# Weight splits moved into cross attention, GpSimd's norm ahead of its scatters, and reordered last rounds of self attention

### What does this kernel compute?

```python
x = x + cross_attention(layernorm(x), ctx, ctx, W_Q, W_K, W_V, W_O)   # x (128, 32, 256), ctx (128, 257, 256), 16 heads of 64
x = x + self_attention(layernorm(x), Wq, bq, Wk, bk, Wv, bv, Wf, bf)  # 16 heads of 16, ALiBi bias
xt = x.reshape(4096, 256)
probs = softmax(xt @ w_router); top1 = argmax(probs); gate = probs[top1]
pos = cumsum(onehot(top1)) - 1; accepted = pos < 160
slot = where(accepted, top1 * 160 + pos, none)
buf = zeros.at[slot].set(xt)
y = (silu(buf @ w_gate) * (buf @ w_up)) @ w_down                      # for each expert
out = xt + where(accepted, y[slot] * gate, 0)
```

### What does the change do?

1. `prepare` no longer splits the key weights. Of the query weights VectorE splits one half there (head pairs 0 to 3), ScalarE rounds both halves. The rest is done at the head of cross attention: ScalarE rounds the key weights in two halves, GpSimd takes their low parts, VectorE the low part of the second half of the query weights. The context tile of the first batch is split after the first four query tiles instead of before them. One `keep_busy` matmul call in `prepare` is left out.
2. In each round of self attention GpSimd computes slots, then the second norm's factor, then scatters; before, the norm came after the scatters.
3. In round 15 the turn of the attention output, its copy, the output projection and the residual of group 15 go ahead of work on group 14, and `keep_busy` calls are moved.

```diff
+def q_half(w, n):
+    return w.rearrange("p (c n) -> p c n", c=KC)[:, :, n * NP // 2 * P:(n + 1) * NP // 2 * P]
...
 # prepare, ScalarE
             act.wait_ge(wq_in, 16)
-            nc.scalar.activation(wq[:, 0, :], wq_raw[:, 1, :], ACT.Copy, scale=DK ** -0.5).then_inc(high, 1)
+            nc.scalar.activation(q_half(wq[:, 0, :], 0), q_half(wq_raw[:, 1, :], 0), ACT.Copy, scale=DK ** -0.5).then_inc(high, 1)
             act.wait_ge(x_turned, 1)
             nc.scalar.activation(xnt[:, 0], x_ps[:, :], ACT.Copy).then_inc(high, 1)
-            act.wait_ge(wk_in, 16)
-            nc.scalar.activation(wkt[:, 0, :, :].rearrange("p a d -> p (a d)"), wkt_raw[:, 1, :], ACT.Copy).then_inc(high, 1)
+            nc.scalar.activation(q_half(wq[:, 0, :], 1), q_half(wq_raw[:, 1, :], 1), ACT.Copy, scale=DK ** -0.5)
...
 # prepare, VectorE
-            dve.scalar_tensor_tensor(out=wq[:, 1, :], in0=wq_raw[:, 1, :], scalar=DK ** -0.5, in1=fp(wq[:, 0, :]),
-                                     op0=ALU.mult, op1=ALU.subtract)
+            dve.scalar_tensor_tensor(out=q_half(wq[:, 1, :], 0), in0=q_half(wq_raw[:, 1, :], 0), scalar=DK ** -0.5,
+                                     in1=q_half(fp(wq[:, 0, :]), 0), op0=ALU.mult, op1=ALU.subtract)
...
-            dve.wait_ge(high, 3)
-            dve.tensor_tensor(wkt[:, 1, :, :].rearrange("p a d -> p (a d)"), wkt_raw[:, 1, :],
-                              fp(wkt[:, 0, :, :]).rearrange("p a d -> p (a d)"), ALU.subtract)
...
 # prepare, TensorE
-            keep_busy(pe, unread, ident, 2)
+            keep_busy(pe, unread, ident, 1)
...
 # cross attention, GpSimd
+            for n in range(2):
+                pairs = slice(n * NP // 2, (n + 1) * NP // 2)
+                pool.wait_ge(wk_hi, n + 1)
+                pool.tensor_tensor(wkt[:, 1, pairs, :], wkt_raw[:, 1, n * NP // 2 * D:(n + 1) * NP // 2 * D].rearrange("p (a d) -> p a d", d=D),
+                                   fp(wkt[:, 0, pairs, :]), ALU.subtract).then_inc(w_split, 1)
             subtract(0, 0)
             subtract(0, 1)
...
 # cross attention, VectorE, between(None, 0)
+                if g is None:
+                    dve.scalar_tensor_tensor(out=q_half(wq[:, 1, :], 1), in0=q_half(wq_raw[:, 1, :], 1), scalar=DK ** -0.5,
+                                             in1=q_half(fp(wq[:, 0, :]), 1), op0=ALU.mult, op1=ALU.subtract).then_inc(wq_split, 1)
...
 # cross attention, TensorE
+                    if g is None and j % QS == 0:
+                        pe.wait_ge(w_split, j // QS + 1)
                     if n is not None:
                         q_to_context(n, j)
                         q_to_context(n, j + 1)
+                        if g is None and j == 0:
+                            pe.wait_ge(wq_split, 1)
...
 # self attention, GpSimd
                 if 0 <= r - 2 < G:
                     slots(r - 2)
-                    scatter(r - 2)
                 if 0 <= r < G:
                     rstd_2(r)
+                if 0 <= r - 2 < G:
+                    scatter(r - 2)
...
 # self attention, ScalarE
+                if r == G - 1:
+                    copy_ot(r)
                 if 0 <= r - 1 < G:
                     copy_xt2(r - 1)
                 if 1 <= r + 2 < G:
                     norm_1(r + 2)
-                if 0 <= r < G:
+                if 0 <= r < G - 1:
                     copy_ot(r)
...
 # self attention, VectorE
+                if r == G - 1:
+                    residual(r)
                 if 0 <= r - 1 < G:
                     choose(r - 1)
-                if 0 <= r < G:
+                if 0 <= r < G - 1:
                     residual(r)
...
 # self attention, TensorE
+                if r == G:
+                    keep_busy(pe, q_b, ident, 2)
                 if r == G + 1:
                     keep_busy(pe, q_b, ident, 1)
                 if 0 <= r - 2 < G:
                     count(r - 2)
-                if r == G:
-                    keep_busy(pe, q_b, ident, 4)
...
                     mix(r, 0)
                     mix(r, 1)
+                if r == G - 1:
+                    keep_busy(pe, q_b, ident, 2)
+                    turn_o(r)
                 if 0 <= r - 1 < G:
                     turn_2(r - 1)
+                if r == G - 1:
+                    out_project(r)
                 if 0 <= r + 1 < G:
                     scores(r + 1)
-                if 0 <= r < G:
+                if 0 <= r < G - 1:
                     turn_o(r)
...
-                if 0 <= r < G:
+                if 0 <= r < G - 1:
                     out_project(r)
```

More of the change, by code:

```diff
@@ L62, in keep_busy, with prepare @@
         pe.matmul(out[:, :], ident[:, :], ident[:, :].unsqueeze(1).broadcast_to([P, 4, P]), start=True, stop=True)
-def prepare(nc, ins, wq, wq_raw, wkt, wkt_raw, wv, wo, wo_raw, cxt, xnt, craw, clast, traw, half, eps, minus, ident, empty, c_in, l_in, t_in, late_in):
+def prepare(nc, ins, wq, wq_raw, wkt, wkt_raw, wv, wo, wo_raw, cxt, xnt, craw, clast, traw, half, eps, minus, ident, empty, c_in, l_in, t_in, wk_in, late_in):
     with ExitStack() as ctx:
@@ L81, in prepare @@
         const_in, x_ld = sem("const_in"), sem("x_ld")
-        wq_in, wk_in = sem("wq_in"), sem("wk_in")
+        wq_in = sem("wq_in")
         high = sem("prepare_high")
-        half_set, aggregated = sem("half_set"), sem("aggregated")
-        moments, rstd_done = sem("moments"), sem("rstd_done")
+        half_set, moments = sem("half_set"), sem("moments")
         xn_done, x_turned = sem("xn_done"), sem("x_turned")
@@ L114, in _ @@
             pool.wait_ge(half_set, 1)
-            pool.wait_ge(moments, 1)
-            pool.tensor_tensor(rstd[:, :, :], mean_var[:, :, 1:2], half[:, :, :], ALU.pow).then_inc(rstd_done, 1)
+            pool.wait_ge(moments, 2)
+            pool.tensor_tensor(rstd[:, :, :], mean_var[:, :, 1:2], half[:, :, :], ALU.pow).then_inc(half_set, 1)
         @block.scalar
@@ L136, in _ @@
                 op = dve.bn_aggr(mean_var[:, c, :], stats[:, c, :])
-            op.then_inc(aggregated, 1)
-            dve.wait_ge(aggregated, 1)
+            op.then_inc(moments, 1)
+            dve.wait_ge(moments, 1)
             dve.tensor_scalar(mean_var[:, :, 1], mean_var[:, :, 1], EPS, None, ALU.add).then_inc(moments, 1)
-            dve.wait_ge(rstd_done, 1)
+            dve.wait_ge(half_set, 2)
             for c in range(KC):
@@ L162, in _, with cross_attention @@
             mm.then_inc(x_turned, 1)
-            keep_busy(pe, unread, ident, 2)
-def cross_attention(nc, ins, wq, wq_raw, wkt, wkt_raw, wv, wo, wo_raw, cxt, xnt, craw, clast, traw, half, eps, minus, ident, empty, c_in, l_in, t_in, late_in, scratch, own):
+            keep_busy(pe, unread, ident, 1)
+def cross_attention(nc, ins, wq, wq_raw, wkt, wkt_raw, wv, wo, wo_raw, cxt, xnt, craw, clast, traw, half, eps, minus, ident, empty, c_in, l_in, t_in, wk_in, late_in, scratch, own):
     with ExitStack() as ctx:
@@ L271, in cross_attention @@
             sem(n) for n in ("aggregated1", "moments1", "rstd_done1", "shift_done", "xn_done1", "xt_hi"))
-        wo_split = sem("wo_split")
+        w_split = sem("w_split")
+        wk_hi, wq_split = sem("wk_hi"), sem("wq_split")
         passed, passed_sp = sem("passed1"), sem("passed_sp")
@@ L428, in _ @@
             pool.wait_ge(late_in, 16 * 3)
-            pool.tensor_copy(wo[:, 0, :], wo_raw[:, 1, :]).then_inc(wo_split, 1)
-            pool.wait_ge(wo_split, 1)
-            pool.tensor_tensor(wo[:, 1, :], wo_raw[:, 1, :], fp(wo[:, 0, :]), ALU.subtract).then_inc(wo_split, 1)
+            pool.tensor_copy(wo[:, 0, :], wo_raw[:, 1, :]).then_inc(w_split, 1)
+            pool.wait_ge(w_split, 3)
+            pool.tensor_tensor(wo[:, 1, :], wo_raw[:, 1, :], fp(wo[:, 0, :]), ALU.subtract).then_inc(w_split, 1)
             with pool.Fori(0, G - 1) as g:
@@ L506, in batches, with k_high @@
                         norm_next(g)
+            def k_high(n):
+                act.wait_ge(wk_in, 16)
+                nc.scalar.activation(wkt[:, 0, n * NP // 2:(n + 1) * NP // 2, :].rearrange("p a d -> p (a d)"),
+                                     wkt_raw[:, 1, n * NP // 2 * D:(n + 1) * NP // 2 * D], ACT.Copy).then_inc(wk_hi, 1)
             def between(g, n):
-                if n is not None:
-                    ct_high(n, 0)
-                if g is not None:
+                if g is None:
+                    k_high(0)
+                else:
+                    if n is not None:
+                        ct_high(n, 0)
                     p_high(g, GB - 1)
@@ L517, in between @@
                     u_take(g, GB - 1)
+                else:
+                    k_high(1)
                 if n is not None:
@@ L647, in between @@
             def between(g, n):
-                if n is not None:
-                    ct_low(n, 0)
-                if g is not None:
+                if g is None:
```

(9 more changed lines are left out.)

### What did one profiled run look like?

The page is one execution under the profiler, slowest core; times in us unless marked ns, Lnnn a source line. Parts: engine busy times, 40 slices in busy tenths (PEclk is TensorE's granted clock), DMA queues, the critical chain, the costliest instruction groups (busy, mean ns, idle before and its releaser), DMA issues. The chain is left out here.

```text
span 1694.6 us, 43188 instructions
## 1 busy us (share of the span) xinstructions
PE 1643.0 (97%) x13976; PEld 1431.9 (85%) x13976; DVE 1110.2 (66%) x2446; ACT 1001.5 (59%) x2547; POOL 906.5 (53%) x1072
## 2 busy tenths in 40 slices
PE   7999999999999999999999999999999999997998
PEld 5888888888888898988888888888887788884987
DVE  6677767676766777667667677767676587772222
ACT  5656566666666666666566656566665577771221
POOL 4828273645546373728282827373644577774233
PEclk9999999999999999999999999999999999997999
DMA  4414141323323241414150514241422366763592
GB/s 179 132 41 118 53 115 65 99 71 87 90 68 100 58 107 51 121 37 128 37 137 24 135 49 109 60 114 59 112 79 56 115 191 202 217 193 124 194 338 73
DMA packets 128538, 183.82 MB, mean 108 GB/s; under 512 B 29961, under 2 KB 77837, under 8 KB 128081
## 3 DMA queue, kind: packets, MB, share of 16 engines
q1 hardware_dynamic: 123376, 170.06, 35.1%
q0 software_dynamic: 4480, 12.14, 1.9%
q10 hardware_dynamic: 608, 0.66, 0.1%
HBM read 147.31 MB, written 37.04 MB: 109 GB/s over the span
## 5 line engine op out<-in xcount | busy, mean ns | idle before, releaser
L387 POOL TENSOR_TENSOR prob<-prob,rinv 128x512 f32<-128x512 f32 x224 | 229.4, 1045 | 456.0 <-DVE rinv L601 455.9
L712 PE MATMUL s_bank<-ct,qu 128*128 128x258 f32 x3072 | 424.5, 287 | 3.9 <-ACT prob L486 1.9
L712 PEld LDWEIGHTS s_bank<-ct,qu 128*128 128x128 f32 x3072 | 391.4, 189 | 25.1 <-ACT prob L486 11.4
L712 PE MATMUL u_bank<-pt,cs 128*128 128x512 f32 x1536 | 378.6, 395 | 0.3 <-ACT pt L454 0.3
L486 ACT ACTIVATE prob<-s_bank,negmax 128x257 f32<-128x257 f32 x512 | 241.4, 474 | 223.5 <-DVE negmax L597 213.6
L712 PEld LDWEIGHTS u_bank<-pt,cs 128*128 128x128 f32 x1536 | 279.7, 188 | 58.6 <-ACT pt L454 0.5
L597 DVE TENSOR_REDUCE negmax<-s_bank 128x1 f32<-128x257 f32 x512 | 205.3, 418 | 80.0 <-PE s_bank L712 80.0
L593 DVE TENSOR_SCALAR u<-u_bank,c_last_group 128x512 f32<-128x512 f32 x128 | 96.2, 751 | 181.7 <-ACT u L475 181.7
L475 ACT ACTIVATE u<-u_bank,c_last_group 128x512 f32<-128x512 f32 x128 | 88.1, 688 | 149.6 <-PE u_bank L712 149.6
L370 POOL TENSOR_TENSOR craw<-craw,clast 128x512 f32<-128x512 f32 x128 | 172.0, 1349 | 8.0 <-DMA clast<-in_ctx 8.0
L380 POOL TENSOR_TENSOR cs<-craw,cs 128x512 fp32r<-128x512 f32 x128 | 170.5, 1332 | 10.3
(11 more groups left out here) (196 smaller groups left out, 2575.2 us busy)
## 6 DMA issues: line engine op xcount, KB each, us to landing
ct_raw<-in_ctx_t SPq DMA_DIRECT2D x128, 258.0 KB, 2.7
craw<-in_ctx SPq DMA_DIRECT2D x128, 256.0 KB, 3.5
w_expert<-in_w_ffn SPq DMA_DIRECT2D x32, 768.0 KB, 6.6
clast<-in_ctx SPq DMA_DIRECT2D x128, 128.0 KB, 3.7
buf_d<-empty_rows SPq DMA_DIRECT2D x16, 642.5 KB, 6.2
rows<-buf_d SPq DMA_DIRECT2D x32, 257.0 KB, 3.5
v_d<-v_sb SPq DMA_DIRECT2D x16, 272.0 KB, 4.2
v_bd<-v_d SPq DMA_DIRECT2D x64, 68.0 KB, 2.3
```

Source lines behind the costliest of these rows:

```text
L387: pool.tensor_tensor(half, half, rinv[:, b % 2, :].unsqueeze(2).broadcast_to([P, RT, P]), ALU.mult).then_inc(p_scaled, 1)
L712: mm = pe.matmul(out, w, m, start=first and i == 0, stop=last and i == len(terms) - 1)
```

### What were the times without the change?

| what | value |
|---|---|
| median of three runs | 1696.65 us |
| the profiled execution, its own time | 1696.37 us |
| its span | 1694.6 us |
| TensorE busy | 1643.0 us (97%) |
| VectorE / ScalarE / GpSimd busy | 1110.2 / 1001.5 / 906.5 us |
| 0 to 14.7 us (prepare): TensorE busy, granted clock | 6.93 us, 0.93 |
| 14.7 to 38 us (first queries, first scores) | 19.36 us, 0.90 |
| 1330 to 1505 us (steady rounds of self attention) | 163.43 us, 1.00 |
| 1505 to 1531 us | 21.21 us, 1.00 |
| 1531 to 1562 us (emptying rounds) | 25.05 us, 0.78 |
| 1562 to 1694 us (experts) | 121.79 us, 0.95 |

### What was predicted before the run?

The prediction took three places, each bound by a chain of short steps, not one engine's summed work: 4.0 (start) + 8 (steady rounds) + 6.5 (emptying rounds) = 18.5 us off 1696.65, so 1678 us, range 1672 to 1688.

### Faster or slower?

The edit hardly moved the run time (+0.19%).

The kernel after takes 1699.93 us (median of 20 runs, 1695.4 to 1705.61), the kernel before 1696.18 us in the same comparison (20 runs, 1693.09 to 1702.33). The ratio is 1.0019, its 95% interval 1.0011 to 1.0027. The profiled execution of after took 1698.43 us and spans 1696.6 us. The forecast was 1678 us.

The account below looks back on a forecast made before the run.

Parts of the forecast that it names:

- The start: Start of cross attention: without key weights and half the query split, preparation ends at about 9.8 us instead of 13.88; gain 4.0 us.
- The steady rounds: Self attention, rounds of 12.9 us: norm first removes 0.6 us of TensorE's idle time each; 8 us over 14 rounds.
- scatters go later, but exponentials have 1.6 us of slack: Steady rounds of self attention: GpSimd's later scatters fit within the exponentials' 1.6 us slack, while scores, maxima and subtraction come earlier.
- the rival named in the forecast: GpSimd becomes the loop, lengthening 14 rounds by 1.2 us each; other gains half kept, 1708 us; chance of slower 0.02.
- The last rounds: Emptying rounds: last output projection starts 6 us sooner and takes 1.9 us instead of 3.76; last scatters 6.5 us earlier.
- the earlier norm alone would set when the output projection starts: Emptying rounds: norm 2.0 us sooner, outputs' turn not behind it, TensorE warm; projection starts near 1531.5 instead of 1535.90.

### Why was the prediction wrong?

The main cause of the slowdown is the order "norm ahead of scatters". Put alone into the kernel before, it made it slower by 6.6 us (1702.55 against 1695.93 us); taken out of the changed kernel, it gave 9.6 us back (1690.37 against 1699.93 us). It moves two scatters of each round into the time in which the expert weights are loaded and the values are stored and read back. The median landing of the store of the values rose from 4.2 to 6.9 us, and TensorE's waits for the values from 1.0 us to 11.1 us in all. That it is this meeting of transfers, and not the order by itself, is shown by one more kernel: the changed kernel with its order kept, but each round's expert weights loaded behind the store of the values, took 1690.3 us. The waits for the values are not the whole loss, though: in the profile of the changed kernel the largest single piece is one long stop of TensorE, described under what stays open.

**The start: right.** Moving the splits of the key weights and of half of the query weights out of the preparation was to give 4.0 us. The first projection began at 10.62 us in place of 14.79, and the start alone measured 1691.7 against 1696.2 us, 4.5 us less (2.5 to 6.4 by the interval).

**The steady rounds: wrong, in two steps.** The wait that the forecast meant to remove did go: TensorE's idle time before the turn of the normed rows, 13.2 us over self attention with its last rounds, became 1.3 us. The forecast let every such 0.6 us shorten a round of 12.9 us. It does not. The failed step is "scatters go later, but exponentials have 1.6 us of slack": that looked at one reader of GpSimd's work. Another closes a loop. VectorE's choice of the expert ends just behind GpSimd's subtraction (0.08 us), the residual and its variances come behind the choice, and GpSimd's next norm waits for the variances. Before, the two scatters, 2.4 us, ran while GpSimd would have waited for these variances; now GpSimd waits about 1.0 us for them and does the scatters afterwards. The forecast took the round before for TensorE's, which was busy for 163.4 of the 175 us of these rounds. The trace of the kernel before shows a chain through GpSimd in it too: from its norm over the turned rows, the scores and their maxima to the subtraction, then slots, scatters and the next norm, 12.92 us later:

```profile
1399.58 0.21 POOL L1036 TENSOR_TENSOR mean_var<-mean_var,epsilon 128x2 f32<-128x2 f32 x1
...
1405.47 1.05 POOL L1051 TENSOR_TENSOR prob_self<-prob_self,rowmax 128x512 f32<-128x512 f32 x1 [0.61 <-DVE rowmax L1256]
...
1412.50 0.21 POOL L1036 TENSOR_TENSOR mean_var<-mean_var,epsilon 128x2 f32<-128x2 f32 x1
```

The new order took the scatters out of that chain and left the one through VectorE's variances, which is just as long. With the traffic of the scatters taken away altogether the rounds still took 12.88 us, made up of 10.44 us of GpSimd's chain and 2.43 us of VectorE's. With GpSimd's other small norm moved ahead of the scatters too, where it waits 0.75 us for its variances, the round took 13.62 us. So no run gave any of the 8 us forecast here, and the rival named in the forecast (GpSimd becomes the loop) was right in its mechanism; its price of 1.2 us a round was too high, since the loop comes to the 12.9 us that a round took anyway.

**The same rounds: a cost that was not in the sum at all.** The forecast counted no transfers. Before, a round's weights of 768 KB were issued at 1399.55 us and the values' store at 1402.65; the scatters were issued at 1397.16 and 1398.59, ahead of both. After, scatters stand at 1408.93 and 1410.36, the weights at 1410.17, the store at 1411.21, and its reader is issued 8.5 us later instead of 4.5. The same queue issues the next weights only behind that reader: before, the weights went out at 1399.55 us, 0.03 us behind the copy that they wait for; after, that copy ended at 1408.81 and the weights went out at 1410.17, so they came closer to the store (1.0 us ahead of it instead of 3.1). A store that lands late thus helps to make the next one late. The scatters do harm without this step as well: with the weights 2.4 us ahead of the store in both, the store's reader followed after 5.7 to 8.1 us in seven rounds of the kernel with the new order alone, and after 3.0 to 4.7 us where the scatters write nothing. Either half undone cures it: scatters that write nothing bring the landing to 4.0 us, and weights issued behind the store bring it to 3.7 us and the kernel to 1690.3 us. By the Trainium skill, "DMA: Bandwidth & Descriptors", section "Queues, rings and completion order", each DMA engine goes round between the queue rows that have work, a packet at a time; by that rule a scatter from GpSimd's queue takes turns with the store on another queue, and the landing of 4.0 us without, 6.9 us with its traffic agrees. The runs do not show how much of the delay is turns between queues and how much is the weights ahead in the store's own queue.

**The last rounds: wrong in size.** The forecast gave them 6.5 us. With the start and the old order of GpSimd they gave 1.3 us (1690.4 against 1691.7 us, within the uncertainty), since TensorE reached the mix of the last group and waited 4.4 us for its values. The failed step is that the earlier norm alone would set when the output projection starts; it started at 1538.50, not at 1531.5. Only its duration came out as forecast, 1.99 us in place of 3.76. Where the values were in time (weights behind the store), the same last rounds took 30.7 us from the last store to the last scatter, against 33.3 to 35.3 us in the three kernels with the old last rounds: 2.6 to 4.6 us, not 6.5.

**What stays open.** The parts add up to less than the whole: start -4.5, last rounds -1.3 and the order alone +6.6 make 0.8 us, against 3.8 us measured; each of these terms is uncertain by about 2 us, and whether the parts also act on each other was not separated. Nor is it settled how the loss divides between waits for values and the following stop:

```profile
1479.12 0.42 PE L1514 MATMUL bank<-w_r,xt 128*128 128x32 f32 x3
1483.89 1.06 PE L1514 MATMUL bank<-w_r,xt 128*128 128x32 f32 x5 [4.35 <-issue]
...
1485.66 3.46 PE L1501 MATMUL bank<-w_f,o_t 128*128 128x256 f32 x8
```

In the profile of the changed kernel TensorE stood still for 4.35 us in the middle of a router product and went on at the lower level of its clock (granted clock 0.52 from 1484 to 1489 us; the output projection took 3.46 us in place of 1.89). Counted from store to store, that round took 20.3 us in place of the 12.9 us of the kernel with the scatters put back. The eight rounds before it, which have six of the seven waits for the values, lost only 0.8 us (104.0 against 103.2). The last scatters of the two kernels lie 5.9 us apart in their profiles, so the stop's round is more than this whole difference, and other rounds gain. The medians differ by 9.6 us, the two profiled executions only by 5.4; what makes up the rest no profile shows.

A stop at the same place of the program is also in the profiles of the kernel with the new start alone (3.41 us) and of the one with GpSimd's new order alone (4.19 us), but not in those of the other five kernels. The first of these has it without the new order, so the order cannot be its only cause; the profiled execution that has it took 1694.56 us, 2.8 us more than that kernel's median. The traces point to what TensorE lacked. All eight have 44 DMA transfers of 16 KB that they call `instruction`, by the name loads of program code. The thirtieth of them started 3.3 to 4.6 us behind the store of its round in the three kernels with the stop; in the five without it, it started between 1.6 us ahead of the store and 0.4 us behind it. And each of the seven stops of 0.9 us or more that the eight profiles put down to `issue` behind the first 40 us ended 1.3 to 1.5 us behind the end of such a transfer (here the transfer ended at 1482.48, TensorE went on at 1483.89). So TensorE most likely waited for its own instructions. Why that transfer came late, whether other transfers held it up, and in how many executions it happens, was not tested.

### What carries over to other kernels?

An operation that stands between two transfers in an engine's order also sets when those transfers start: before moving a scatter, look at which loads and stores are under way where it will land, and whose data the next stage waits for. In a pipeline of rounds, follow a moved operation to all its readers until the chain closes on itself; a wait taken from the busiest engine gives nothing when a second loop of nearly the same length, here 12.87 us against 12.9, stands behind it. Before a slowdown is put down to an engine's waits, compare the rounds one by one: seven waits of 11.1 us in all cost the rounds in which six of them stand under 1 us, and a single stop cost 7.4 us. When an engine waits for a result, work that nobody needs soon belongs into that wait and not behind it.

### What did the hardware show that was not expected?

VectorE's `scalar_tensor_tensor` on 128x64 elements with both inputs in SBUF takes 0.23 us by itself. When GpSimd's `tensor_tensor` on 128x512 elements was under way at its start, it took up to 2.45 us (mostly 0.98, or 2.43), and in each case in which it took 0.32 us or more it ended 0.08 to 0.09 us behind the end of GpSimd's operation; beside two such operations back to back (2.05 us) it waited for both. Beside a small one of 0.72 us (128x2) that began 0.10 us after it, it took 0.22 us. VectorE's `tensor_tensor` with one input in PSUM (128x512, 0.68 us) and its reductions kept their time beside GpSimd. By the Trainium skill, "GPSIMD Engine Reference", section "Specifications", GpSimd's interfaces to SBUF are shared with VectorE, and VectorE's instructions that have two SBUF inputs contend with it there; the durations here (0.23 us alone, 0.98 or 2.43 us beside GpSimd) agree with that.
